# Parked attention rows: paired order with four reads per stack, or plain order with twelve

## The chip, the cores and the metric

The kernel runs on one core of one Trainium2 chip. The metric is the device time of one execution in microseconds (us); less is better. A profiled execution gives a trace, and all durations below come from the one profiled execution of the kernel before.

## The reference

Input x has 4 sequences of 512 tokens, 256 wide. Two layers follow one another, each an attention and a feed-forward part, each part with a residual and a layer norm:

```python
x = _layernorm(x + _L0_attn_ref(x, wq, wk, wv, wo, bern_u))   # 16 heads of 16, rope, keys 0..50 and 256..511 only
x = _layernorm(x + _L0_ffn_ref(x, ...))                       # 32 experts, 8 chosen per token
x = _layernorm(x + _L1_attn_ref(x, wq, bq, wk, bk, ...))      # 16 heads of 16, all 512 keys
x = _layernorm(x + _L1_ffn_ref(x, ...))                       # 1024 wide, integer weights with scales
```

All of it is float32. The kernel multiplies on TensorE in a reduced format, so q and k are each cut into a high part (`st_hi`) and a low part (`st_lo`), whose sum is the float32 value.

## The kernel before

TensorE (PE), VectorE (DVE), ScalarE (ACT), GpSimd (POOL) and SyncE (SP) each run a program of their own; semaphores tie them. SP issues every DMA, in the order of its program. The order of the work in an attention layer is a list of steps (`attention_plan`), which every engine walks through, taking from each step its own share.

For each of the four sequences b the steps that matter here are these.

- **chunk** (with rope also **turn** and **clamp**), j = 0 to 3: 128 rows of q or k for 8 heads, 512 tokens wide. `j // 2` is the half (heads 0 to 7 or 8 to 15), `j % 2` says q or k. PE multiplies (line 1191), the parts `st_hi` and `st_lo` are made by ACT (lines 652 and 685) and by DVE or POOL (933, 579).
- SP then stores both parts to a DRAM tensor `park` (line 495). The order it has there is made so that the read is simple: for each half and for q or k there are two blocks o (even and odd heads), and in each block three copies s (high, low, high for q; high, high, low for k) of 64 rows. A chunk takes 4 stores of 64 partitions; in the first layer k takes 8, since only the columns of the keys in use are stored, in two pieces (51 and 256 columns).
- **stack** (b, half): SP waits until q and k of that half are in DRAM (line 502) and reads them into `qs` and `ks` (line 507). Four reads, each of 48 partitions by 4 heads, bring the three copies of 16 rows under one another: partitions 0 to 47 for even heads and 64 to 111 for odd heads. Each partition's 4 heads lie next to one another in DRAM, so the read of q, and in the second layer of k, is one piece of 8 KB for each partition.
- **max** (b, 0 to 63): PE multiplies q and k of one head and one block of queries (line 1234; it waits for the stack of its half at units 0 and 32), DVE takes the row maximum (993).
- **shift** (b, half): the maxima are turned (1241), copied (ACT, 678), sent through DRAM (`park_m`, SP lines 511 and 513) into one more partition of `qs`. **score** (1253), the exponential (ACT 693) and **pv** (1268) follow.

For a chunk to come out of PE with the rows where the stores want them, the columns of wq and wk are put in another order on the chip: `w0_raw` and `w1_raw` are loaded, and ACT copies them into `w0` and `w1` column by column (`pair_columns`, line 636), four copies at the start and two in the expert part. The first products wait for these copies (`w_paired`). The tables that go by the same rows (`rope`, `hmask`, `bqk`) are loaded in four pieces, every fourth partition each.

Semaphores count what has landed: `L.parked` the stores of a chunk, `L.stacked` the reads of a half (16 each, `STACK_N` reads), `ld_w0`, `ld_rope`, `ld_gate` and `ld_w1` the loads. The buffers `st_hi` and `st_lo` are two each, so a chunk also waits until the stores of the chunk two before have landed.

Of the kernel before, what the change touches and what calls it, by code (L numbers as in the profile page):

```python
# [21 lines left out]
P = 128  # L22
B, T, D = 4, 512, 256
KD = D // P
NT = T // P
H, HD = 16, 16
# [139 lines left out]
def build(nc, x_nat_d, x_t_d, w0_d, w1_d, wr_d, bern_d, alpha_d, moe_d, sel_d, bqk_d, bv_d, bo_d,  # L166
# [5 lines left out]
    with ctx:  # L172
# [52 lines left out]
        w0_raw = place("w0_raw", [P, 4, KD, D], f32, at=top[0] - 4 * P_RING * T)  # L225
# [6 lines left out]
        w1_raw = place("w1_raw", [P, 2, KD, D], f32, at=top[0] - 4 * 4 * T)  # L232
# [76 lines left out]
        park = nc.dram_tensor("park", (2, 2, 2, 2, 3, P // 2, T), f32).ap()  # L309
# [12 lines left out]
        ld_rope, ld_gate, w_paired = sem("ld_rope"), sem("ld_gate"), sem("w_paired")  # L322
# [46 lines left out]
        STACK_N = 4  # L369
# [6 lines left out]
        def parked(L, c):  # L376

            return L.parked[c % 2], (128 if L.rope and c % 2 else 64) * (c // 2 + 1)
# [49 lines left out]
        MOE_SPLIT, MOE_LOGITS, MOE_CHOOSE, MOE_SPREAD, MOE_PARK, MOE_PAIR = 3, 5, 6, 8, 12, 24  # L428
# [5 lines left out]
        def _(sp):  # L434
            for b in range(B):
                sp.dma_start(x_t[:, :, b * T:(b + 1) * T],
                             x_t_d[:, b * T:(b + 1) * T].rearrange("(k p) t -> p k t", p=P)).then_inc(ld_x[b], 16)
                if b == 0:
                    sp.dma_start(w0_raw[:], w0_d[:, 0:4]).then_inc(ld_w0, 16)
                    for p in range(4):  # L440
                        sp.dma_start(rope[p:P:4], rope_d[32 * p:32 * p + 32]).then_inc(ld_rope, 16)
                    sp.dma_start(w0[:, 4:6], w0_d[:, 4:6]).then_inc(ld_gate, 16)
                if b == 1:
                    for p in range(4):
                        sp.dma_start(hmask[p:P:4], hmask_d[32 * p:32 * p + 32]).then_inc(ld_gate, 16)
                    for dst, src in ((bmask, bmask_d), (tailm, tail_d), (bern, bern_d), (ident, ident_d)):
                        sp.dma_start(dst[:], src).then_inc(ld_gate, 16)
            sp.dma_start(x_nat[:], x_nat_d.rearrange("(n p) d -> p n d", p=P)).then_inc(ld_nat, 16)
            for dst, src in ((wr, wr_d), (gsc, gsc_d), (usc, usc_d), (iota, iota_d)):
# [24 lines left out]
            def attention(L):  # L474
                for kind, b, j in L.plan:
# [7 lines left out]
                    if kind == ("clamp" if L.rope else "chunk"):  # L483
# [6 lines left out]
                        for part, first, end, by in ((st_hi, 0, 2 - which, 2 - which), (st_lo, 1 + which, 1 + which, 1)):  # L490
                            copies = (end - first) // by + 1
                            for o in range(2):
                                for to, at, n in cuts:
                                    rows = part[c % 2][o * P // 2:(o + 1) * P // 2, None, at:at + n].bitcast(f32)
                                    sp.dma_start(park[b % 2, which, half, o, first:end + 1:by, :, to:to + n].rearrange("s m t -> m s t"),  # L495
                                                 rows.to_broadcast([P // 2, copies, n])).then_inc(L.parked[c % 2], 16)
                    if kind == "stack":
# [23 lines left out]
            for u in range(GROUPS * B * G_CH):  # L521
# [3 lines left out]
                if u == MOE_PARK:  # L525
                    sp.wait_ge(ln_done, B)
                    sp.dma_start(w1_raw[:], w1_d[:, 0:2]).then_inc(ld_w1, 16)
# [927 lines left out]
```

## Time and profile before

| | |
|---|---|
| time, median of 3 runs | 1338.51 us (1335.09 to 1342.71) |
| profiled execution: time | 1337.62 us |
| profiled execution: span of the instructions | 1335.8 us |
| PE busy | 87% of the span |
| DVE, ACT, POOL busy | 61%, 36%, 13% |
| DMA | 94.91 MB |
| first attention and routing | to about 427 us |
| experts | about 427 to 865 us |
| second attention | about 867 to 1190 us |
| second feed-forward | from about 1190 us |

Busy time is what an engine spent on its instructions. SP has no busy time in that table, as it only issues; its work is seen in the timeline and in the chain, as "SPq". The chain of waits is followed back from the last instruction: it names at each moment the work that the end waited for. A DMA in the chain stands with the time from its issue to the landing.

### The profile page before, as it was taken

Reading aid. Unit: us, or ns where it says so; the run is one execution under the profiler, and the core shown is the slowest. Engines: PE = TensorE matmul, PEld = TensorE weight load, DVE = VectorE, ACT = ScalarE, POOL = GpSimd, SP = SyncE. Lnnn points to the kernel's source line nnn. Section 1 sums busy time; section 2 is a strip of 40 time slices with the busy share of each in tenths; the row PEclk is TensorE's granted clock in tenths of the full one; section 3 lists DMA queues with packets and bytes.
Section 4 is the critical chain, followed back from the end, with each engine's and each line's share of the span. In section 5 each row is a group of like instructions: output and inputs, shape, how many; then the busy total and the mean of one; then the engine's idle time right before and its main releaser. Section 6 shows DMA issues by size and latency. Waiting matters only on the chain.

```text
span 1335.8 us, 16253 instructions
## 1 busy us (share of the span) xinstructions
PE 1161.4 (87%) x5872; PEld 753.9 (56%) x5872; DVE 821.3 (61%) x1674; ACT 483.8 (36%) x872; POOL 178.0 (13%) x121
## 2 busy tenths in 40 slices
PE   4589988989966899999999999667899999889996
PEld 1243333434435688888888888533344443368885
DVE  3556657564765857666656656536688887544444
ACT  2015543545422323222222222110666666742221
POOL 5412131120111101101101100140001010110000
PEclk9678987987757999999999999775899999999998
DMA  7524151331011142232132111066054634000000
GB/s 229 116 58 92 44 111 29 77 53 37 2 39 58 42 143 92 63 99 94 62 99 92 63 64 56 0 152 132 26 120 96 122 85 129 2 0 17 13 4 32
DMA packets 49472, 94.91 MB, mean 71 GB/s; under 512 B 11600, under 2 KB 22384, under 8 KB 45808
## 3 DMA queue, kind: packets, MB, share of 16 engines
q1 hardware_dynamic: 49392, 93.87, 27.4%
q8 instruction: 47, 0.77, 0.2%
q14 instruction: 33, 0.27, 0.1%
HBM read 68.57 MB, written 25.27 MB: 70 GB/s over the span
## 4 chain that ended last, share of the span: by engine, by line
PE 66%; DVE 18%; DMA 5%; issue 3%; ACT 3%; POOL 3%; SPq 2%; DVEq 0%; POOLq 0%; ACTq 0%
PE bank L1306 23%; PE bank L1315 13%; PE bank L1253 7%; PE bank L1268 6%; PE bank L1191 5%; DVE mx L993 3%; PE bank L1234 3%; DMA ks<-park 3%; PE bank L1297 2%; DVE stats L791 2%; SPq L495 1%; PE bank L1218 1%; ACT probs L693 1%; DMA park<-st_lo 1%; PE bank L1278 1%
## 5 line engine op out<-in xcount | busy, mean ns | idle before, releaser
L993 DVE TENSOR_REDUCE mx<-bank 128x1 f32<-128x307 f32 (+1 forms) x512 | 269.5, 574 | 85.1 <-PE bank L1234 84.3
L693 ACT ACTIVATE probs<-bank 128x512 f32<-128x512 f32 (+1 forms) x448 | 243.9, 593 | 170.9 <-PE bank L1253 170.4
L1234 PE MATMUL bank<-ks,qs 48*128 48x308 f32 (+1 forms) x512 | 201.5, 476 | 41.9 <-DVE mx L993 31.9
L1253 PE MATMUL bank<-qs,ks 64*128 64x512 f32 (+1 forms) x448 | 174.1, 490 | 20.4 <-ACT probs L693 16.4
L1253 PEld LDWEIGHTS bank<-qs,ks 64*128 64x128 f32 (+1 forms) x448 | 71.4, 188 | 185.5 <-ACT probs L693 128.5
L741 ACT ACTIVATE silu<-bank 128x512 f32<-128x512 f32 x96 | 57.4, 598 | 280.5 <-PE bank L1306 280.5
L1306 PE MATMUL bank<-x_th,m_hi 128*128 128x512 f32 x384 | 152.5, 397 | 6.7 <-DVE prod L1058 6.7
L1306 PE MATMUL bank<-x_th,m_lo 128*128 128x512 f32 x384 | 151.7, 395 | 0.0
L1306 PE MATMUL bank<-x_tl,m_hi 128*128 128x512 f32 x384 | 150.4, 392 | 0.0
L1058 DVE TENSOR_TENSOR prod<-bank,silu 128x512 f32<-128x512 f32 x96 | 66.2, 690 | 123.4 <-PE bank L1306 123.4
L1234 PEld LDWEIGHTS bank<-ks,qs 48*128 48x128 f32 x512 | 92.6, 211 | 82.9 <-DVE mx L993 62.3
L1268 PE MATMUL bank<-probs,v_aug 128*32 128x512 f32 (+1 forms) x896 | 130.6, 657 | 2.4 <-ACT probs L693 2.4
L1315 PE MATMUL bank<-m_hi,h_hi 128*128 128x256 f32 x384 | 111.5, 290 | 22.7 <-DVE h_lo L1070 22.7
L1191 PE MATMUL bank<-x_t,w 128*128 128x512 f32 x192 | 108.1, 701 | 15.3 <-DVE x_t L914 14.6
L1315 PE MATMUL bank<-m_hi,h_lo 128*128 128x256 f32 x384 | 110.6, 288 | 0.0
L1315 PE MATMUL bank<-m_lo,h_hi 128*128 128x256 f32 x384 | 110.5, 288 | 0.0
L1064 DVE TENSOR_TENSOR hid<-prod,c_wide 128x512 f32<-128x512 f32 x96 | 91.0, 948 | 19.4 <-DVE prod L1058 19.3
L1315 PEld LDWEIGHTS bank<-m_hi,h_hi 128*128 128x128 f32 x384 | 75.1, 196 | 31.1 <-DVE h_lo L1070 27.1
L556 POOL TENSOR_TENSOR m_lo<-m_raw,m_hi 128x2304 fp32r<-128x2304 f32 x8 | 41.1, 5140 | 326.9 <-DVE m_hi L872 326.9
L1306 PEld LDWEIGHTS bank<-x_th,m_hi 128*128 128x128 f32 x384 | 73.4, 191 | 19.9 <-DVE prod L1058 7.1
L1306 PEld LDWEIGHTS bank<-x_tl,m_hi 128*128 128x128 f32 x384 | 72.8, 190 | 16.1
L1306 PEld LDWEIGHTS bank<-x_th,m_lo 128*128 128x128 f32 x384 | 73.2, 191 | 11.6
(167 smaller groups left out, 1686.6 us busy)
## 6 DMA issues: line engine op xcount, KB each, us to landing
park<-st_hi SPq DMA_DIRECT2D x48, 256.0 KB, 3.5
qs<-park SPq DMA_DIRECT2D x32, 384.0 KB, 5.6
c_wide<-park_c SPq DMA_DIRECT2D x64, 192.0 KB, 2.8
m_raw<-in_moe SPq DMA_DIRECT2D x8, 1152.0 KB, 6.3
c_wide<-park_c SPq DMA_DIRECT2D x64, 128.0 KB, 2.8
park<-st_lo SPq DMA_DIRECT2D x48, 128.0 KB, 3.4
ks<-park SPq DMA_DIRECT2D x16, 384.0 KB, 9.8
c_wide<-park_c SPq DMA_DIRECT2D x64, 64.0 KB, 2.7
```

What stands on the lines that cost most here:

```text
L556: nc.gpsimd.tensor_tensor(m_lo[n % 2][:], m_raw[n % 2][:], m_hi[n % 2][:].bitcast(f32), ALU.subtract).then_inc(moe.w_lo, 1)
L693: nc.scalar.activation(probs[0:n, s % P_RING, :], score_b[s % SCORE_N][0:n, :], ACT.Exp, scale=HD ** -0.5).then_inc(L.exp_done, 1)
L741: nc.scalar.activation(silu[u % 2][:], gate_b[u % 2][:], ACT.Silu).then_inc(moe.silu_done, 1)
L993: V.reduce_max(mx[:, par, qt, h:h + 1], max_b[n % MAX_N][:, first:], AX).then_inc(L.max_done, 1)
L1058: V.tensor_tensor(prod[u % 2][:], up_b[u % 2][:], silu[u % 2][:], ALU.mult).then_inc(moe.prod_done, 1)
L1064: V.tensor_tensor(hid[u % 2][:], prod[u % 2][:], c_wide[u % CSLOTS][:], ALU.mult).then_inc(moe.hid_done, 1)
L1191: last = mm(o[:], w[:, k, cols], x_t[:, k, xs], start=(k == 0), stop=(k == KD - 1))
L1234: mm(max_b[n % MAX_N][:, first:], qs[b % 2][rows, h // 2, qt * P:(qt + 1) * P], ks[b % 2][rows, h // 2, first:], start=True, stop=True).th ...
L1253: mm(score_b[s % SCORE_N][0:n, :], ks[b % 2][rows, h // 2, at:at + n], qs[b % 2][rows, h // 2, :], start=True, stop=True).then_inc(L.score ...
L1268: last = mm(pv_b[32 * i:32 * i + 32, :], v_aug[b % 2][0:n, kc, 4 * quad + i, :], probs[0:n, s % P_RING, :], start=(kc == 0), stop=(kc == L ...
L1306: last = mm(o, w[:, k_cols(k)], x[:, k, xs], start=(i == 0), stop=(i == len(terms) - 1))
L1315: last = mm(o, h[:, qs_], w, start=(first and i == 0 and q % 2 == 0), stop=(final and i == 2), skip_group_check=True)
```

## The change

The rows are parked in plain order, as they come out of the product with the weights as given. The DRAM tensor holds for each part (high, low) and for q and k its 256 rows of 512. A chunk takes 2 stores of 128 partitions (4 for k of the first layer), each part is stored once. A stack takes twelve reads of 16 partitions by 4 heads: for q and for k, for each of three copies, for even and odd heads. The column copies on ACT and the raw weight tiles are gone; `w0` and `w1` are loaded by one DMA each, `rope`, `hmask` and `bqk` too. `rope` and the tables of the gate now stand right behind `w0`, ahead of the second quarter of x, and the first products wait for all seven of these loads.

```diff
-        park = nc.dram_tensor("park", (2, 2, 2, 2, 3, P // 2, T), f32).ap()
+        park = nc.dram_tensor("park", (2, 2, 2, D, T), f32).ap()
...
-        STACK_N = 4
+        STACK_N = 12
...
-                    sp.dma_start(w0_raw[:], w0_d[:, 0:4]).then_inc(ld_w0, 16)
-                    for p in range(4):
-                        sp.dma_start(rope[p:P:4], rope_d[32 * p:32 * p + 32]).then_inc(ld_rope, 16)
-                    sp.dma_start(w0[:, 4:6], w0_d[:, 4:6]).then_inc(ld_gate, 16)
...
+                    sp.dma_start(w0[:], w0_d).then_inc(ld_w0, 16)
+                    for dst, src in ((rope, rope_d), (hmask, hmask_d), (bmask, bmask_d), (tailm, tail_d), (bern, bern_d),
+                                     (ident, ident_d)):
+                        sp.dma_start(dst[:], src).then_inc(ld_w0, 16)
...
-                        for part, first, end, by in ((st_hi, 0, 2 - which, 2 - which), (st_lo, 1 + which, 1 + which, 1)):
-                            copies = (end - first) // by + 1
-                            for o in range(2):
-                                for to, at, n in cuts:
-                                    rows = part[c % 2][o * P // 2:(o + 1) * P // 2, None, at:at + n].bitcast(f32)
-                                    sp.dma_start(park[b % 2, which, half, o, first:end + 1:by, :, to:to + n].rearrange("s m t -> m s t"),
-                                                 rows.to_broadcast([P // 2, copies, n])).then_inc(L.parked[c % 2], 16)
+                        for i, part in enumerate((st_hi, st_lo)):
+                            for to, at, n in cuts:
+                                sp.dma_start(park[b % 2, i, which, half * P:(half + 1) * P, to:to + n],
+                                             part[c % 2][:, at:at + n].bitcast(f32)).then_inc(L.parked[c % 2], 16)
...
-                        for which, stacks in enumerate((qs, ks)):
-                            first = L.col_at[0] if which else 0
-                            for o in range(2):
-                                rows = park[b % 2, which, j, o].rearrange("s (r p) t -> (s r) p t", p=4)
-                                sp.dma_start(stacks[b % 2][64 * o:64 * o + 3 * HD, 4 * j:4 * j + 4, first:].bitcast(f32),
-                                             rows[:, :, first:]).then_inc(L.stacked[j], 16)
+                        for which, (stacks, order) in enumerate(((qs, (0, 1, 0)), (ks, (0, 0, 1)))):
+                            for seg, i in enumerate(order):
+                                heads = park[b % 2, i, which, j * P:(j + 1) * P, :].rearrange("(p o r) t -> o r p t", o=2, r=HD)
+                                for odd in range(2):
+                                    at = 64 * odd + HD * seg
+                                    first = L.col_at[0] if which else 0
+                                    sp.dma_start(stacks[b % 2][at:at + HD, 4 * j:4 * j + 4, first:].bitcast(f32),
+                                                 heads[odd][:, :, first:]).then_inc(L.stacked[j], 16)
...
-            act.wait_ge(ld_w0, 16)
-            for i in range(4):
-                pair_columns(w0, w0_raw, i)
...
-                if u == MOE_PAIR:
-                    act.wait_ge(ld_w1, 16 * 9)
-                    for i in range(2):
-                        pair_columns(w1, w1_raw, i)
...
-                            if b == 0 and j < 2:
-                                pe.wait_ge(w_paired, 2 * j + 1 + (kind == "turn"))
+                            if b == 0 and j == 0:
+                                pe.wait_ge(ld_w0, 16 * 7)
```

SP's order at the first q chunk, the first k chunk and the first stack of the first layer, before (L495 are the stores, L507 the reads; partitions x columns, or partitions x heads x columns):

```order
L495 DMA park<-st_hi_82 64x2x512 x2
L495 DMA park<-st_lo_84 64x512 x2
L495 DMA park<-st_hi_83 64x2x51
L495 DMA park<-st_hi_83 64x2x256
L495 DMA park<-st_hi_83 64x2x51
L495 DMA park<-st_hi_83 64x2x256
L495 DMA park<-st_lo_85 64x51
L495 DMA park<-st_lo_85 64x256
L495 DMA park<-st_lo_85 64x51
L495 DMA park<-st_lo_85 64x256
L507 DMA qs_74<-park 48x2048 x2
L507 DMA ks_75<-park 48x4x307 x2
```

The same place in the changed kernel (L484 are the stores, L498 the reads):

```order
L484 DMA park<-st_hi_81 128x512
L484 DMA park<-st_lo_83 128x512
L484 DMA park<-st_hi_82 128x51
L484 DMA park<-st_hi_82 128x256
L484 DMA park<-st_lo_84 128x51
L484 DMA park<-st_lo_84 128x256
L498 DMA qs_74<-park 16x4x512 x6
L498 DMA ks_75<-park 16x4x307 x6
```

Twelve stores became six and four reads became twelve.

SP's first loads, before (w_51 is w0):

```order
L436 DMA x_t<-in_x_t 128x2x512
L439 DMA w_raw<-in_w 128x2048
L441 DMA rope<-in_rope 32x1024 x4
L442 DMA w_51<-in_w 128x1024
L436 DMA x_t<-in_x_t 128x2x512
L445 DMA hmask<-in_hmask 32x32 x4
L447 DMA bmask<-in_bmask 16x256
L447 DMA tailm<-in_tail 16x256
L447 DMA bern<-in_bern 16x1
L447 DMA ident<-in_ident 128x128
```

And in the changed kernel:

```order
L433 DMA x_t<-in_x_t 128x2x512
L436 DMA w_51<-in_w 128x3072
L439 DMA rope<-in_rope 128x1024
L439 DMA hmask<-in_hmask 128x32
L439 DMA bmask<-in_bmask 16x256
L439 DMA tailm<-in_tail 16x256
L439 DMA bern<-in_bern 16x1
L439 DMA ident<-in_ident 128x128
L433 DMA x_t<-in_x_t 128x2x512 x3
```

The second quarter of x now comes behind all tables; the first quarter is still first.

## Rows read from the trace of the kernel before

**Rows 1.** Timeline at the start: start us, us, engine, line, tiles, [idle before <-releaser]
```profile
7.97 4.08 ACT L636 ACTIVATE w<-w_raw 128x512 f32<-128x512 f32 x4 [5.97 <-DMA w_raw<-in_w]
...
14.55 1.19 PE L1191 MATMUL bank<-x_t,w 128*128 128x512 f32 x1 [14.55 <-DVE x_t L914]
...
33.23 0.43 DVE L928 TENSOR_SCALAR roped<-rot 128x512 f32<-128x512 f32 x1 [1.87 <-POOL rot L574]
34.80 0.63 ACT L685 ACTIVATE st_hi<-roped 128x512 fp32r<-128x512 f32 x1 [4.22 <-DMA park<-st_lo]
```

**Rows 2.** Chain of waits, first layer, stack (2, 0): start us, us, what
```profile
159.51 0.60 SPq L495
...
164.03 2.05 DMA park<-st_lo
...
166.13 0.33 SPq L507
...
167.60 8.12 DMA ks<-park
```

**Rows 3.** Chain of waits, second layer, from the first stores to the first shift
```profile
878.57 0.60 SPq L495
...
880.63 3.13 DMA park<-st_lo
...
883.81 0.31 SPq L507
...
885.10 10.50 DMA ks<-park
...
926.39 7.39 DMA park_m<-nm_t
```

**Rows 4.** Timeline, DVE at the start of the second layer
```profile
877.34 0.14 DVE L938 COPY gate_s<-bern 16x1 f32<-16x1 f32 x1
```

**Rows 5.** Waits of the whole run: waiter <- releaser: us in total, times, longest us
```profile
PE bank L1234 <- DMA ks<-park: 8.7, 4, 6.8
```

**Rows 6.** DMA issues: xcount, KB each, us to landing; first stack of layer two, read by read
```profile
qs<-park SPq DMA_DIRECT2D x1, 384.0 KB, 4.6
qs<-park SPq DMA_DIRECT2D x1, 384.0 KB, 6.6
ks<-park SPq DMA_DIRECT2D x1, 384.0 KB, 8.5
ks<-park SPq DMA_DIRECT2D x1, 384.0 KB, 10.5
```

**Rows 7.** DMA issues, whole run: k reads of the first layer, stores of the result
```profile
ks<-park SPq DMA_DIRECT2D x16, 230.2 KB, 7.9
out_y<-y SPq DMA_DIRECT2D x4, 512.0 KB, 2.9
```

**Rows 8.** SP's time for one issue of a result's store: ns min/median/max
```profile
L541 SPq DMA_DIRECT2D out_y<-y x4: 372/384/410, 1230.9 to 1332.5; - x4
```

**Rows 9.** Windows: engines' busy us (x), PEclk, DMA share, GB/s; stack reads, then weight loads
```profile
886.00:893.00 7.00, 2.40 (x15) 1.72 (x13) 0.88 (x3) 1.20 (x2) 0.00 (x0) 0.89 1.02 165
6.60:9.20 2.60, 0.00 (x0) 0.00 (x0) 2.30 (x3) 1.23 (x2) 1.50 (x2) 1.00 1.02 412
```

**Rows 10.** Timeline, layer two: SP begins stacks (1,1), (2,0), (2,1); PE first uses each
```profile
972.73 0.78 SPq L507 DMA_DIRECT2D qs<-park  x2
985.64 0.73 PE L1234 MATMUL bank<-ks,qs 48*128 48x512 f32 x2
...
1001.74 0.77 SPq L507 DMA_DIRECT2D qs<-park  x2
1015.20 0.73 PE L1234 MATMUL bank<-ks,qs 48*128 48x512 f32 x2
...
1035.77 0.77 SPq L507 DMA_DIRECT2D qs<-park  x2
1048.62 0.73 PE L1234 MATMUL bank<-ks,qs 48*128 48x512 f32 x2
```

More of the change, by code:

```diff
@@ L224, in build @@
         probs = place("probs", [P, P_RING, T], f32)
-        w0_raw = place("w0_raw", [P, 4, KD, D], f32, at=top[0] - 4 * P_RING * T)
         v_aug = [place(f"v_aug{i}", [P, NT, H, 32], f32) for i in range(2)]
@@ L231, in build @@
         roped = [place(f"roped{i}", [P, T], f32) for i in range(4)]
-        w1_raw = place("w1_raw", [P, 2, KD, D], f32, at=top[0] - 4 * 4 * T)
         rot = place("rot", [P, 2, T], f32)
@@ L321, in build @@
         ld_w0, ld_w1, ld_nat, ld_rest = sem("ld_w0"), sem("ld_w1"), sem("ld_nat"), sem("ld_rest")
-        ld_rope, ld_gate, w_paired = sem("ld_rope"), sem("ld_gate"), sem("w_paired")
         pool_chain = sem("pool_chain")
@@ L376, in parked @@
         def parked(L, c):
-            return L.parked[c % 2], (128 if L.rope and c % 2 else 64) * (c // 2 + 1)
+            return L.parked[c % 2], (64 if L.rope and c % 2 else 32) * (c // 2 + 1)
         moe = Phase()
@@ L426, in build @@
         spread_b = [bank[2], bank[3], bank[2], side_b]
-        MOE_SPLIT, MOE_LOGITS, MOE_CHOOSE, MOE_SPREAD, MOE_PARK, MOE_PAIR = 3, 5, 6, 8, 12, 24
+        MOE_SPLIT, MOE_LOGITS, MOE_CHOOSE, MOE_SPREAD, MOE_PARK = 3, 5, 6, 8, 12
         FFN_SPLIT = 10
@@ L438, in _ @@
                 if b == 0:
-                    sp.dma_start(w0_raw[:], w0_d[:, 0:4]).then_inc(ld_w0, 16)
-                    for p in range(4):
-                        sp.dma_start(rope[p:P:4], rope_d[32 * p:32 * p + 32]).then_inc(ld_rope, 16)
-                    sp.dma_start(w0[:, 4:6], w0_d[:, 4:6]).then_inc(ld_gate, 16)
[L443 to L447, printed above, removed]
+                    sp.dma_start(w0[:], w0_d).then_inc(ld_w0, 16)
+                    for dst, src in ((rope, rope_d), (hmask, hmask_d), (bmask, bmask_d), (tailm, tail_d), (bern, bern_d),
+                                     (ident, ident_d)):
+                        sp.dma_start(dst[:], src).then_inc(ld_w0, 16)
             sp.dma_start(x_nat[:], x_nat_d.rearrange("(n p) d -> p n d", p=P)).then_inc(ld_nat, 16)
-            for dst, src in ((wr, wr_d), (gsc, gsc_d), (usc, usc_d), (iota, iota_d)):
+            for dst, src in ((wr, wr_d), (bqk, bqk_d), (gsc, gsc_d), (usc, usc_d), (iota, iota_d)):
                 sp.dma_start(dst[:], src).then_inc(ld_rest, 16)
@@ L526, in _ @@
                     sp.wait_ge(ln_done, B)
-                    sp.dma_start(w1_raw[:], w1_d[:, 0:2]).then_inc(ld_w1, 16)
-                    sp.dma_start(w1[:, 2:4], w1_d[:, 2:4]).then_inc(ld_w1, 16)
+                    sp.dma_start(w1[:], w1_d).then_inc(ld_w1, 16)
                     for dst, src in ((bv, bv_d), (bo, bo_d), (dsc, dsc_d)):
                         sp.dma_start(dst[:], src.partition_broadcast(P)).then_inc(ld_w1, 16)
-                    for p in range(4):
-                        sp.dma_start(bqk[p:P:4], bqk_d[32 * p:32 * p + 32]).then_inc(ld_w1, 16)
                 if u % (B * G_CH) == B * G_CH - 1 and u // (B * G_CH) + 2 < GROUPS:
@@ L631, in spread @@
                 nc.scalar.activation(c_t[blk % 3][:], spread_b[blk][0:E_N, :], ACT.Copy).then_inc(moe.ct_done, 1)
-            def pair_columns(to, raw, i):
-                act_in = raw[:, i].rearrange("q k (c p u) -> q (k c) u p", c=2, p=4)
-                nc.scalar.activation(to[:, i].rearrange("q k (c u p) -> q (k c) u p", c=2, p=4), act_in, ACT.Copy) \
-                    .then_inc(w_paired, 1)
             def attention(L):
@@ L889, in attention @@
                         if L.rope and b == 0 and j == 0:
-                            dve.wait_ge(ld_rest, 16 * 5)
+                            dve.wait_ge(ld_rest, 16 * 6)
                             link(V.tensor_copy(wrh[:], wr[:]))
@@ L918, in attention @@
                         if b == 0 and j == 0:
-                            dve.wait_ge(ld_rope, 16 * 4)
+                            dve.wait_ge(ld_w0, 16 * 7)
                         if i == 0 and 4 * b + j:
@@ L942, in attention @@
                         dve.wait_ge(L.split_done, 4 * b + 4)
-                        if b == 0:
-                            dve.wait_ge(ld_gate, 16 * 9)
                         for c in range(KD):
@@ L1072, in _ @@
             dve.wait_ge(ln_done, 2 * B)
-            dve.wait_ge(ld_w1, 16 * 9)
+            dve.wait_ge(ld_w1, 64)
             attention(L1)
@@ L1203, in attention @@
                         o = claim(L.use[step])
-                        if b == 0:
-                            pe.wait_ge(ld_gate, 16 * 9)
                         for k in range(KD):
@@ L1356, in _ @@
             pe.wait_ge(ln_done, 2 * B)
-            pe.wait_ge(ld_w1, 16 * 9)
-            pe.wait_ge(w_paired, 6)
+            pe.wait_ge(ld_w1, 64)
             attention(L1)
```

## The prediction

> **What bounds the kernel now.** I read the chain of waits first. It runs mostly over TensorE, but at a few places over DMAs: there the way of q and k through DRAM sets the end. At stack (2, 0) of the first layer [rows 2] the k stores are issued from 159.51 on, the last one at 164.03 lands 2.05 us later, the reads begin at 166.13 and the last lands at 167.60 + 8.12 = 175.72. So the stores take 166.1 - 159.5 = 6.6 us and the reads 9.6 us. At the start of the second layer [rows 3] the stores take 883.76 - 878.57 = 5.2 us and the reads 895.60 - 883.81 = 11.8 us, and later the store of the maxima (926.39) needs 7.39 us, as it stands behind the reads of the next stack on the same queue. Then I read who waits for these reads: TensorE, four times, 8.7 us in all, the longest 6.8 [rows 5]. The reader should see two different prices there: what quicker reads can give back is at most those 8.7 us and a part of the shift's wait, while slower reads cost their whole delay at each such place.
>
> The reads are not slow for want of DMA engines. From 886 to 893 us only stack reads run: the DMA share is 1.02, so every engine is taken up all the time, and they move 165 GB/s. From 6.6 to 9.2 us the same engines move weights and the rope table at 412 GB/s, also at 1.02 [rows 9]. The four reads land in equal steps, at 888.4, 890.8, 893.1 and 895.6 [rows 3, 6], their issues about 0.4 us apart from 883.81 to 885.10: 2.4 us for each 384 KB, after a first delay of 4.6 - 2.4 = 2.2 us. What differs from the weight loads is the target, 48 neighbouring partitions in place of 128. In the rope load there are only 32 partitions, but every fourth one; so I hold neighbours, not few partitions, to be what holds the engines up.
>
> **The change, part by part.**
>
> *Column copies on ACT.* Four copies, 4.08 us, end at 12.05. The first product starts at 14.55 and waits for DVE's repaired x [rows 1]. Nothing is won. Without DVE's work as a cover they would cost up to their 4.08 us, and their removal would win that. The two copies in the expert part, about 2 us of ACT, lie beside TensorE's work there; nothing.
>
> *First loads.* Before, x, w, rope and the rest of w are, by their shapes, 2.5 MB ahead of the second quarter of x; after, the same bytes stand there, and small tables besides. At 412 GB/s 2.5 MB take 6.4 us, with the first delay well under the 14.55 at which x is ready. Nothing; the bound upwards is what the tables would need beyond that.
>
> *Stores of a chunk.* In the first layer k goes from eight issues of 0.60 us [rows 2] to four, for which I take 0.38 us, as the stores of the result have, also from 128 partitions [rows 8], up to 0.60. The last is issued after 1.2 to 1.8 us and lands 2.05 us later, 3.3 to 3.9 us in all against 6.6: I take 3.0 us won. In the second layer a chunk has two issues; 0.4 us and then 2.9 us to landing, which 512 KB from 128 partitions need [rows 7], make 3.3 to 3.6 us against 5.2: I take 1.6 us. At the start of the second layer the k chunk is ready at 877.48 [rows 4], but SP is busy with the q stores until 878.57 [rows 3]; two issues in place of four end that: 1.1 us more. At the start of the first layer ACT waits with the fourth chunk for the stores of the second until 34.80, though DVE was ready at 33.66 [rows 1]: 1.1 us won.
>
> *Reads of a stack.* The same bytes, but twelve reads of 128 KB, each to 16 neighbouring partitions. Such a read is not in the trace. SP's issues, 0.38 to 0.60 us each [rows 2, 8], take 4.5 to 7.2 us and hide behind the transfers if one transfer takes longer than that. From below, a read takes a third of the 2.4 us, 0.8 us, if the rate stays 165 GB/s (lower still, if the engines come near 412 GB/s; see the rivals). From above it takes the whole 2.4 us, if each partition's 8 KB need that time however many neighbours there are. I take 1.2 us. It is nearer to the lower end, since the bytes are a third; it is not that end, since the same 16 engines now crowd on a third of the neighbours, and crowding is what made 165 of 412. It is an estimate between two bounds, and the weakest number here. The k reads of the first layer carry 230.2 of 384 KB [rows 7], so 0.7 us. A stack then takes 2.2 + 12 x 1.2 = 16.6 us in the second layer and 2.2 + 6 x 1.2 + 6 x 0.7 = 13.6 us in the first. Against 11.8 and 9.6 that is 4.8 and 4.0 us more.
>
> The Trainium skill's page "SBUF — State Buffer", section "Door 1: The DMA port swizzle (why `[64,N]` ≈ `[32,N]`)", has a price of its own: partitions 0 to 15 reach 4 of 16 ports, and of partitions 0 to 47 the busiest ports hold 8, so a read to 16 would take half the time of a read to 48, 1.2 us, and the sum would be the same; no run here shows a read to 16 yet.
>
> *The sum.* Stores and reads together: second layer +4.8 - 1.6 = +3.2 us for each stack, first layer +4.0 - 3.0 = +1.0 us, and each counts as far as it goes beyond what the stack had to spare.
> - First layer: stacks (2, 0) and (3, 0) had nothing to spare, 2 x 1.0 = +2.0; the start -1.1.
> - Second layer, first stack: +3.2 - 1.1 = +2.1. Shift behind the reads of stack (1, 0): +3.2.
> - Stacks (1, 1), (2, 0), (2, 1): with 11.8 us for the reads they land at 984.5, 1013.5 and 1047.6, and TensorE comes to them at 985.64, 1015.20 and 1048.62 [rows 10]. They had 1.1, 1.7 and 1.0 us: +2.1, +1.5, +2.2. Stack (3, 1) had nothing, one of the four waits: +3.2.
>
> In all 2.0 - 1.1 + 2.1 + 3.2 + 2.1 + 1.5 + 2.2 + 3.2 = +15.2 us. The profiled execution took 1337.62 us, 0.9 below the median of the three runs; with the sum 1352.8, say **1353 us**, slower by 1.1%. SP stays 3 to 5 us longer in a stack; behind it stand the stores of the next chunk, which would queue behind the reads' bytes anyway.
>
> **The rivals.** About 0.5%, 6.7 us, is what a measurement of this kernel can tell from no change. The sum crosses zero at about 1.0 us for a read, so that one number decides.
>
> *The reads keep their rate* (0.8 us each). For: their bytes and engines are the same. Then the second layer's stack takes 11.8 us as now and the first layer's 9.9. Only the stores' gain is left: -2.7 at the start of the second layer, -1.6 at the shift, and the other three waits of TensorE, 1.9 us in all [rows 5], vanish; -1.1 at the start. -7.3: about 1330 us.
>
> *The reads get quicker, and the kernel faster.* Mechanism: even and odd heads alternate, read by read, between the two halves of the partitions; if the engines drift apart, some write to one half while others write to the other, and crowd less. Then SP's issues set the pace, 0.5 us: 11 x 0.5 + 2.2 + 0.3 = 8.0 us for a stack, 3.8 less. It decides at the two waits that have most to give: -6.5 at the first stack of the second layer (6.8 were waited), at most -5.4 at the shift, -1.9 at the others, -1.1: about 1323 us. It becomes a gain from 1.0 us for a read downwards. Against it: the four reads of now alternate between the halves as well, and land in equal steps of 2.4 us, with no gain from it [rows 6]. The Trainium skill's page "DMA: Bandwidth & Descriptors", section "Why a DMA increments its semaphore by 16 and not by 1", says that an outermost size of 16 is spread over all 16 engines, which is what this rival needs. By that rule the trace disagrees in part: all engines were taken up at 165 GB/s.
>
> *Each read still needs 2.4 us.* For: time may go by the bytes of a partition. A stack would take 31 us, 17.6 more than now in the second layer after the stores' gain, and 12.6 in the first; at the same places some 140 us: about 1478 us. Against: a transfer of a third of the bytes on the same engines.
>
> *The change does not do what it says*, because some other wait (the shift, DVE's maxima) ends last at most places: about 1337 us. The chain names the DMAs, so I give it little.
>
> **How the numbers follow.** Forecast, a read over 1.0 us and well under 2.4: 0.60. Rate kept: 0.20, mostly within the bound, as 1330 is at its edge. Quicker reads: 0.13. 2.4 us: 0.03. No effect: 0.04. Faster by over 0.5%: 0.13 + 0.04 of the rate's 0.20 = 0.17. Same: 0.16 + 0.04 + 0.05 for a forecast that comes in small = 0.25. Slower: 0.55 + 0.03 = 0.58. The range leaves out the quicker reads and the 2.4 us; it reaches from the kept rate, 1330, to a read of 1.35 us, which adds 0.15 x 12 = 1.8 us at six places of the second layer and 1.4 at two of the first, some 14 us: 1367 us. The forecast's own range is 1342 to 1367.
>
> **What would show it.** Right: the twelve reads land in steps of about 1.2 us for q, the last about 16 us after the first issue in the second layer; TensorE's wait for `ks` from `park` grows from 8.7 to over 20 us, at more than four places; GB/s in a stack's stretch falls to near 110 at a DMA share near 1; the stores land within 3.3 to 3.9 us; the first product stays at about 14.5 us. Wrong: reads in steps of 0.8 us or less, or a first product that is held back by the tables, or new waits at the shift that the reads don't explain.

## The result and the profile after

The changed kernel takes 1330.68 us (median of 8 runs, 1327.39 to 1334.47) beside 1338.32 for the kernel before in the same comparison: a ratio of 0.9934, 95% interval 0.9916 to 0.9952. It is faster by 0.7%; the forecast was 1353 and slower. The profiled execution took 1330.84 us.

The waits of the whole run, for `park` (in us: total, times, longest), stand against [rows 5]:

```profile
PE bank L1205 <- DMA ks<-park: 9.2, 1, 9.2
...
PE bank L1224 <- DMA qs<-park_m: 2.5, 1, 2.5
```

The four waits have become one. That one is longer than its predecessor (9.2 against 6.8), but not because the data came later: TensorE came earlier. Quicker stores also free `st_hi` and `st_lo` sooner. In the second attention ACT waited 6.6 us for these buffers before and 3.0 after (waits, before and then after), and TensorE's products of v behind ACT's work waited 2.71 and 1.27 us before, 0.23 and 0.21 after:

```profile
ACT st_hi L652 <- DMA park<-st_lo: 6.6, 2, 4.0
```
```profile
ACT st_hi L634 <- DMA park<-st_lo: 3.0, 2, 1.5
```

The chain of waits at this place, the first stack of the second layer, stands against [rows 3]:

```profile
871.02 0.32 SPq L484
871.38 2.36 DMA park<-st_lo
873.74 0.02 SPq L491
873.79 0.33 SPq L498
...
879.88 8.10 DMA ks<-park
...
918.90 6.69 DMA park_m<-nm_t
```

From the first k store to the last landing are 873.74 - 871.02 = 2.7 us (before 5.2), from the first read to the last landing 879.88 + 8.10 - 873.79 = 14.2 us (before 11.8). What the stores won, 2.5 us, the reads gave back, 2.4. This stack is the slowest of the second layer's eight: they take 12.8 to 14.2 us from the first issue to the last landing, where the kernel before took 11.1 to 12.3. The store of the maxima, which stands behind the next stack's reads, takes 6.69 where it took 7.39.

Read by read (DMA issues: KB each, us from issue to landing), the first and last read of this stack, then the last of stack (2, 0) in the first layer:

```profile
qs<-park SPq DMA_DIRECT2D x1, 128.0 KB, 3.0
...
ks<-park SPq DMA_DIRECT2D x1, 128.0 KB, 8.1
...
ks<-park SPq DMA_DIRECT2D x1, 76.8 KB, 5.3
```

The first lands 3.0 us after its issue, the other eleven within 873.79 + 3.0 = 876.8 and 887.98: **1.02 us for a read** of 128 KB. In the eight stacks of the second layer it is 0.90 to 1.02 us. In the window below the engines are taken up, and move less than the 165 GB/s of [rows 9] (stretch, length, busy us of PE, PEld, DVE, ACT, POOL, PEclk, DMA share, GB/s):

```profile
876.50:887.00 10.50, 1.87 (x12) 1.27 (x10) 0.76 (x2) 1.20 (x2) 1.91 (x2) 0.75 1.05 131
```

At stack (2, 0) of the first layer, SP's timeline (start, us, line, tiles) stands against [rows 2]:

```profile
159.73 0.80 SPq L484 DMA_DIRECT2D park<-st_hi  x2
160.57 0.93 SPq L484 DMA_DIRECT2D park<-st_lo  x2
162.92 2.66 SPq L498 DMA_DIRECT2D qs<-park  x6
165.62 2.77 SPq L498 DMA_DIRECT2D ks<-park  x6
```

The k stores take 162.9 - 159.7 = 3.2 us (before 6.6). The twelfth issue ends at 165.62 + 2.77 = 168.39 and took 0.43, so it began at 167.96 and landed at 167.96 + 5.3 = 173.3: 10.3 us for the reads (before 9.6). The six k reads there land 0.48 us apart.

At the start the first product waits as long as before, and ACT's fourth chunk now waits for DVE and no longer for stores [rows 1] (timelines of PE and ACT):

```profile
14.53 2.05 PE L1164 MATMUL bank<-x_t,w 128*128 128x512 f32 x2 [14.53 <-DVE x_t L889]
...
33.97 0.63 ACT L667 ACTIVATE st_hi<-roped 128x512 fp32r<-128x512 f32 x1 [3.18 <-DVE roped L903]
```

Where the time went is read from three windows whose bounds are the first expert product and the first products of second attention and second feed-forward. Before:

```profile
0.00:413.04 413.04, 327.43 (x1356) 151.21 (x1357) 241.29 (x660) 151.82 (x284) 92.50 (x70) 0.81 0.31 73
413.04:869.84 456.80, 418.31 (x2351) 365.01 (x2349) 292.39 (x475) 118.44 (x204) 50.19 (x22) 0.97 0.23 74
869.84:1183.21 313.37, 279.25 (x1392) 118.97 (x1393) 217.05 (x401) 173.24 (x318) 26.90 (x19) 0.92 0.41 92
```

After:

```profile
0.00:406.08 406.08, 321.07 (x1357) 148.39 (x1357) 240.48 (x660) 147.25 (x280) 92.58 (x70) 0.82 0.30 66
406.08:863.22 457.14, 418.72 (x2350) 365.06 (x2349) 292.16 (x475) 116.33 (x202) 50.20 (x22) 0.97 0.23 74
863.22:1175.91 312.69, 280.51 (x1392) 119.10 (x1393) 217.04 (x401) 173.15 (x318) 26.92 (x19) 0.91 0.40 79
```

The second attention is the same (313.4 and 312.7); the forecast had put +14.3 there. The first attention with the routing is 7.0 us shorter; the forecast had +0.9. Of these 7.0 us 6.4 are TensorE's busy time (327.4 to 321.1) at the same products, so mostly granted clock; the idle time is 85.6 and 85.0. One place shows it, four products of one chunk, half as fast in one trace as in the other, at a granted clock of 0.50 (1.2 GHz) and 1.00 (2.4 GHz); in both chains the same products stand ahead of them, with waits of about the same length (windows, before and then after):

```profile
230.63:234.34 3.71, 3.71 (x7) 1.17 (x6) 0.52 (x2) 0.00 (x0) 0.00 (x0) 0.50 0.42 133
```
```profile
228.21:230.12 1.91, 1.91 (x6) 0.67 (x6) 0.69 (x2) 0.11 (x1) 0.00 (x0) 1.00 0.00 0
```

### The profile page after: what moved, and what is told of

It is laid out like the page before. It is cut to its first block, busy times and chain, and to the rows that moved or that the text cites. A ratio compares the mean times of both kernels' runs of the same rounds, so it can differ in the third digit from the quotient of the medians.

```text
span 1328.5 us, 16280 instructions
## 1 busy us (share of the span) xinstructions
PE 1156.7 (87%) x5872; PEld 751.2 (57%) x5872; DVE 820.2 (62%) x1674; ACT 477.0 (36%) x866; POOL 178.1 (13%) x121
## 2 busy tenths in 40 slices
DMA packets 51601, 87.35 MB, mean 66 GB/s; under 512 B 11169, under 2 KB 20929, under 8 KB 50113
## 4 chain that ended last, share of the span: by engine, by line
PE 70%; DVE 18%; issue 3%; ACT 3%; POOL 3%; DMA 2%; SPq 0%; DVEq 0%; POOLq 0%; ACTq 0%
PE bank L1277 23%; PE bank L1286 13%; PE bank L1224 7%; PE bank L1239 7%; PE bank L1164 6%; DVE mx L966 4%; PE bank L1205 3%; PE bank L1268 2%; PE bank L1189 2%; DVE stats L766 2%; ACT probs L675 1%; PE bank L1249 1%; DVE x_nat L775 1%; PE bank L1111 1%; DVE h_lo L1043 1%
## 5 line engine op out<-in xcount | busy, mean ns | idle before, releaser
L1164 PE MATMUL bank<-x_t,w 128*128 128x512 f32 x192 | 108.1, 701 | 15.3 <-DVE x_t L889 14.5
L1277 PEld LDWEIGHTS bank<-x_th,m_lo 128*128 128x128 f32 x384 | 73.5, 191 | 11.8
```

The costliest lines, as they stand in the source:

```text
L1164: last = mm(o[:], w[:, k, cols], x_t[:, k, xs], start=(k == 0), stop=(k == KD - 1))
L1277: last = mm(o, w[:, k_cols(k)], x[:, k, xs], start=(i == 0), stop=(i == len(terms) - 1))
```

## The experiments

**The theory** after the result: the wide stores win more than was taken (3.4 us in the first layer, 2.5 in the second, for 3.0 and 1.6), and a read to 16 neighbouring partitions costs less (1.0 us for 1.2). **Rivals**: the alternation of even and odd halves quickens the reads; the column copies or the loads gave the gain; the bytes stored, a third fewer, gave it; all of it is clock. Every kernel below computes the whole reference.

| kernel | time, us | ratio to before (95%) | first part / second attention of the profiled run, us | PE busy in the first part |
|---|---|---|---|---|
| before | 1338.3 | | 413.0 / 313.4 | 327.4 |
| after | 1330.7 | 0.9934 (0.9916 to 0.9952) | 406.1 / 312.7 | 321.1 |
| e1, before with reads split | 1358.1 | 1.0148 (1.0119 to 1.0177) | 419.1 / 327.6 | 327.6 |
| e2, after with half stores | 1345.1 | 1.0046 (1.0018 to 1.0074) | 418.5 / 317.0 | 331.1 |
| e3, one half first | 1330.2 | 0.9954 (0.9929 to 0.9979) | 405.9 / 308.9 | 322.6 |
| e4, every fourth partition | 1321.1 | 0.9868 (0.9840 to 0.9896) | 406.6 / 306.5 | 320.9 |
| e5, wide stores, two rows outermost | 1574.3 | 1.1793 (1.1755 to 1.1832) | | |
| e6, half stores in layer one | 1341.4 | 1.0027 (0.9997 to 1.0057) | 415.4 / 313.7 | 328.0 |
| e7, copies kept | 1332.6 | 0.9967 (0.9938 to 0.9995) | 420.6 / 312.7 | 339.5 |
| e8, every third partition | 1324.0 | 0.9913 (0.9881 to 0.9945) | 406.1 / 306.3 | 321.1 |
| e9, before with wide stores | 1327.5 | 0.9926 (0.9895 to 0.9957) | 408.9 / 310.0 | 326.8 |
| e10, both halves in a read | 1317.9 | 0.9846 (0.9818 to 0.9874) | 400.2 / 302.3 | 314.8 |

### e1: the reads alone

```diff
-                                sp.dma_start(stacks[b % 2][64 * o:64 * o + 3 * HD, 4 * j:4 * j + 4, first:].bitcast(f32),
-                                             rows[:, :, first:]).then_inc(L.stacked[j], 16)
+                                for seg in range(3):
+                                    at = 64 * o + HD * seg
+                                    sp.dma_start(stacks[b % 2][at:at + HD, 4 * j:4 * j + 4, first:].bitcast(f32),
+                                                 rows[HD * seg:HD * seg + HD, :, first:]).then_inc(L.stacked[j], 16)
```

> The kernel before, with each read of 48 partitions issued as three reads of 16 neighbouring partitions (12 reads per stack), all else as before: paired order, stores of 64 partitions, pieces of 8 KB. Theory 'crowding' (the time of a read goes by how many neighbouring partitions it goes to): reads land in steps of 1.0 us as in the changed kernel, a second-layer stack takes 13 to 14 us in place of 11.8, the stores stay at 5 to 6.6 us, and the time is about 7 us above before (some 1345), which would also show that the change's gain lies in the stores. Rival 'pieces' (the 2 KB pieces make the changed kernel's reads what they are): steps of 0.8 us or less, the same 11.8 us for a stack, and no change from before.

20 us slower; six waits for stacks instead of four, and the shift waits longer:

```profile
PE bank L1236 <- DMA ks<-park: 18.4, 6, 8.8
...
PE bank L1255 <- DMA qs<-park_m: 5.9, 1, 5.9
```

The first and the last read of layer two's first stack, in e1's chain:

```profile
889.66 0.31 SPq L509
...
894.65 8.79 DMA ks<-park
```

So smaller reads to 16 neighbours are slower, also with pieces of 8 KB: 894.65 + 8.79 - 889.66 = 13.8 us against 11.8. With the old stores in place this costs +14.3 us in the second attention, by coincidence what the forecast had for reads and stores together. The expectation for the whole was 7 us; 20 were measured.

### e2 and e6: the stores alone, made narrow again

```diff
-                            for to, at, n in cuts:
-                                sp.dma_start(park[b % 2, i, which, half * P:(half + 1) * P, to:to + n],
-                                             part[c % 2][:, at:at + n].bitcast(f32)).then_inc(L.parked[c % 2], 16)
+                            for o in range(2):
+                                for to, at, n in cuts:
+                                    row = half * P + o * P // 2
+                                    sp.dma_start(park[b % 2, i, which, row:row + P // 2, to:to + n],
+                                                 part[c % 2][o * P // 2:(o + 1) * P // 2, at:at + n].bitcast(f32)) \
+                                        .then_inc(L.parked[c % 2], 16)
```

(In e6 the halves are made with `size = P // 2 if L.rope else P`, in the first layer alone.)

> The changed kernel with each store cut into two of 64 partitions (4 per chunk, 8 for k of the first layer), same bytes, plain order. Theory 'stores' (the gain comes from fewer issues of stores): stores of a chunk take about 1.2 us more in the second layer and 2.4 us more for k in the first, and the time rises by 3 to 6 us above the changed kernel (1334 to 1337). Rival 'bytes' (the gain comes from storing a third fewer bytes): stores longer by under 0.5 us and the time as in the changed kernel, 1331.

> The changed kernel with the stores cut in halves in the first layer alone. Theory (the first layer's stores count for much more than TensorE's named waits, since TensorE's granted clock falls there after idle time): about 12 of the 14 us that halving both layers cost, about 1342 us, with TensorE's busy time some 9 us above the 1156.7 of the changed kernel at the same number of products. Rival (the second layer's first stack and shift pay): about +3, 1334, busy time unchanged.

e2 is 14 us slower than the changed kernel, more than expected. SP's timeline of e2, the k chunk of the second layer's first stack and the reads behind it:

```profile
883.62 1.24 SPq L486 DMA_DIRECT2D park<-st_hi  x2
884.89 1.24 SPq L486 DMA_DIRECT2D park<-st_lo  x2
888.00 1.26 SPq L501 DMA_DIRECT2D qs<-park  x3
```

Four issues of 0.6 us and the landing make 4.4 us where two made 2.7. An issue from 64 partitions takes longer (0.6) than one from 128 (0.32 to 0.43). e6 lies between, 10 us above the changed kernel, so most of the 14 us come from the first layer's stores. Its waits for stacks rose from 9.2 to 13.1 us in all and TensorE's busy time by 7.3: the stores' delay and the granted clock together. The rival (+3) is out. So is the rival of the bytes: e2 moves 87.36 MB, like the changed kernel (87.35), and is slow; e9, below, moves 94.89, like the kernel before (94.91), and is fast.

### e3, e4, e8: where the rows of a read land

e3 does all reads to one half of the partitions and then those to the other; e4 and e8 spread the 16 rows of a read:

```diff
-                            for seg, i in enumerate(order):
...
-                                for odd in range(2):
+                            for odd in range(2):
+                                for seg, i in enumerate(order):
```
```diff
-                                    at = 64 * odd + HD * seg
+                                    at = 64 * odd + seg
...
-                                    sp.dma_start(stacks[b % 2][at:at + HD, 4 * j:4 * j + 4, first:].bitcast(f32),
+                                    sp.dma_start(stacks[b % 2][at:64 * odd + 64:4, 4 * j:4 * j + 4, first:].bitcast(f32),
```

(e4; in e8 the slice is `at:64 * odd + 3 * HD:3`. In e4 and e10 the row of the maxima moves to partition 63 of each half, and the products for the maxima take 63 rows.)

> The changed kernel with the order of the twelve reads changed: for q and for k first the three reads to partitions 0 to 47, then the three to 64 to 111. Theory 'drift' (reads that alternate between the halves overlap a little, which is why a step is 1.0 and not 1.2 us): steps grow to 1.2 us, a second-layer stack takes 16 us, and the time rises by 8 to 15 us. Rival 'no overlap' (a step is 1.0 us whatever read comes next): steps and time as in the changed kernel, 1331.

> The changed kernel with the 16 rows of a read put on every fourth partition (64 x odd + copy + 4 x row) in place of 16 neighbours; the shift's row is partition 63 and 127, and the maxima multiply 63 rows in place of 48. Theory 'crowding': a read no longer goes to neighbours and takes 0.6 us or less, so that SP's issues of 0.43 us nearly set the pace; a stack takes 8 to 10 us, TensorE's wait for the first stack of the second layer falls from 9.2 to about 5 us, and the time falls by 6 to 10 us, to about 1323. Rival 'pieces': steps stay at 1.0 us and the time at 1331.

> The changed kernel with a read's 16 rows on every third partition instead of neighbours or every fourth. Theory (it is how many rows fall on the same neighbourhood of partitions that sets a read's time): between the two, steps of 0.75 to 0.9 us for q and 11 to 12 us for a stack of the second layer; 1322 to 1328 us. Rival 1 (any gap is enough): steps of 0.64 at SP's pace as with every fourth, 1321. Rival 2 (every fourth won for the rows of the maxima or the shift, not for the spread): steps of 1.0 as with neighbours, 1331.

e3 is the changed kernel's equal in time. If the alternation of halves helped, e3 would be slower; its stacks of the second layer take 12.0 to 13.7 us, and its second attention is 3.8 us shorter in the profiled run. That rival falls. e4 is faster than both kernels. Its chain at the second layer's first stack, and a window in it:

```profile
879.18 0.59 SPq L498
879.82 0.60 SPq L498
...
882.37 2.79 DMA ks<-park
```
```profile
876.00:884.00 8.00, 2.99 (x16) 2.26 (x16) 1.48 (x5) 1.20 (x2) 2.97 (x2) 0.90 0.62 183
```

Most reads land 2.5 to 3.0 us after their issue, the last like the first: the reads no longer queue up (two in the middle took 3.6 and 4.0, at one SP issue of 1.56 us). The DMA share is 0.62 instead of 1.05 at 183 instead of 131 GB/s, and SP's issue, 0.6 us for spread rows instead of 0.43, sets the pace. The stack takes 882.37 + 2.79 - 874.41 = 10.8 us, where 8 to 10 were expected, as the issues had been put at 0.43. The same rows, bytes and count as in the changed kernel, only other partitions: **neighbours hold the engines up.** The Trainium skill ("SBUF — State Buffer", section "Door 1: The DMA port swizzle (why `[64,N]` ≈ `[32,N]`)") says that bits 2 to 4 of a partition's number choose one of eight clusters and bit 6 one of its two ports; 16 neighbours then reach 4 ports with four rows each, every fourth of a half 8 ports with two rows each, so, as an estimate from that page, half the time. The trace agrees roughly: the engines' share fell from 1.05 at 131 GB/s to 0.62 at 183, which is 0.42 of the engines' time for each byte.

e8, every third, should have lain between. Its window does:

```profile
876.00:884.00 8.00, 2.35 (x14) 1.68 (x12) 0.83 (x3) 1.19 (x2) 2.39 (x2) 0.86 0.72 197
```

The share is 0.72. In this stack the q reads land 0.73 to 0.76 us apart, at the lower edge of the 0.75 to 0.9 expected and above SP's pace of 0.64; over the eight stacks of the second layer a step is 0.67 to 0.79 us, in e4 0.65 to 0.75. So the difference is there, but small beside SP's pace, and the times of e4 and e8 can't be told apart (1321.1 and 1324.0, overlapping intervals). e8 leaves the row of the maxima where it was, and its second attention takes 306.3 us like e4's 306.5 (312.7 in the changed kernel), so that e4's gain there doesn't come from that row.

### e5 and e9: the stores alone, made wide

```diff
-                            copies = (end - first) // by + 1
-                            for o in range(2):
+                            for m in range(first, end + 1, by):
...
-                                    sp.dma_start(park[b % 2, which, half, o, first:end + 1:by, :, to:to + n].rearrange("s m t -> m s t"),
-                                                 rows.to_broadcast([P // 2, copies, n])).then_inc(L.parked[c % 2], 16)
+                                    sp.dma_start(park[b % 2, which, half, :, m, :, to:to + n],
+                                                 part[c % 2][:, at:at + n].bitcast(f32)).then_inc(L.parked[c % 2], 16)
```

> The kernel before with its reads left as they were (four of 48 partitions) and only the stores made wide: each of the three copies of a chunk goes in one store of 128 partitions (two for k in the first layer) instead of two of 64; the same bytes. Theory (the stores give the gain): the last landing of a chunk comes after about 3.2 us in the second layer (5.0 to 5.2 before) and 4.7 in the first layer's k (6.6), about 1.9 us won at each; since halving the changed kernel's stores (1.5 and 3.3 us) cost 14 us in all, this gives 8 to 12: 1327 to 1331 us. Rival 1 (a store's time counts only where TensorE was named as waiting for the reads): 3 to 5 us, about 1334. Rival 2 (the gain came from the start, the column copies and loads): 1338.

236 us slower, which no theory had. A window of e5 in which only stores run, and the last store of a chunk in its chain:

```profile
34.00:50.00 16.00, 0.00 (x0) 0.00 (x0) 0.43 (x1) 0.63 (x1) 2.48 (x2) 0.60 0.13 48
```
```profile
1103.56 18.56 DMA park<-st_lo
```

The DMA share is 0.13, what two of 16 engines make when they are taken up all the time. The store's DRAM side has 2 blocks of 64 rows outermost. The Trainium skill ("DMA: Bandwidth & Descriptors", "Why a DMA increments its semaphore by 16 and not by 1") lets the number of engines be the largest up to 16 that divides the slowest dimension of both sides: here 2, and the trace agrees. e5 therefore says nothing on the width of stores. e9 has 128 rows outermost, with the rows of a chunk in the order r, odd, head:

```diff
-        park = nc.dram_tensor("park", (2, 2, 2, 2, 3, P // 2, T), f32).ap()
+        park = nc.dram_tensor("park", (2, 2, 2, 3, P, T), f32).ap()
...
-                                rows = park[b % 2, which, j, o].rearrange("s (r p) t -> (s r) p t", p=4)
+                                rows = park[b % 2, which, j].rearrange("m (r o p) t -> o (m r) p t", o=2, p=4)
```

> The kernel before with a chunk's 128 rows paired in the order r, odd, head (r outermost) in place of odd, r, head, so that a copy of a chunk is one store with 128 rows outermost and the reads keep their 48 partitions: three stores of 128 partitions for a chunk instead of four of 64 (six instead of eight for k in the first layer), the same bytes, the same four reads. The tables of the start come in eight loads instead of four, and ACT's copies in halves (both lay under DVE's work at the start). Theory (the time of the stores is what the change won): the last landing after 3.2 us in the second layer (5.0 to 5.2 before) and about 4.3 in the first layer's k (6.6), stacks still 11 to 12 us: 1325 to 1331 us. Rival 1 (stores count only at the named waits): 1334. Rival 2 (the stores are not what won): 1338 or more.

1327.5 us, as the theory had it. SP's timeline of e9 at the second layer's first stack, and the last read in its chain:

```profile
873.35 0.82 SPq L493 DMA_DIRECT2D park<-st_hi  x2
874.22 0.45 SPq L493 DMA_DIRECT2D park<-st_lo  x1
876.80 0.78 SPq L505 DMA_DIRECT2D qs<-park  x2
```
```profile
878.09 10.44 DMA ks<-park
```

Stores 876.80 - 873.35 = 3.4 us (5.2 before), reads 878.09 + 10.44 - 876.80 = 11.7 us, as before; at stack (2, 0) of the first layer the k stores take 4.1 us (6.6 before). So the stores alone win about 10 us by the ratio, with the column copies still there. The twelve reads of the changed kernel on top of wide stores cost 3 us or nothing that can be told (the intervals overlap); as the changed kernel also makes two stores of a chunk where e9 makes three, this is not the price of the reads alone.

### e7: the column copies kept

```diff
+            act.wait_ge(ld_gate, 16)
+            for i in range(4):
+                nc.scalar.activation(w0[:, i], w0_raw[:, i], ACT.Copy).then_inc(w_paired, 1)
```

> The changed kernel with ACT's copies of the weight columns kept (as plain copies from a raw buffer): four at the start, two in the expert part. The prediction put these at nothing: 1331 us, within 2, the first product still at 14.5. Rival (the copies or the order of the first loads gave part of the gain): up to 4 us more at the start, 1335, with the first product later than 14.5.

1332.6 us, and the first product still at 14.5: nothing that can be told from the changed kernel, as predicted. The profiled execution shows something else. It took 1345.29 us, 14 more than the changed kernel's, with the same wait of 9.1 us for a stack. Its first part:

```profile
0.00:420.61 420.61, 339.48 (x1356) 155.12 (x1357) 240.83 (x660) 149.44 (x284) 92.48 (x70) 0.77 0.28 63
```

TensorE's busy time is 18.4 us longer for the same products, at a mean granted clock of 0.77 instead of 0.82. The 12 executions of e7 range from 1326.73 to 1345.29. So the clock of the first part differs between executions of one kernel, by more than the change is worth; a difference of two profiles there is not one of two kernels. In the second attention the profiles of after and e7 agree within 0.1 us.

### e10: one read for both halves

```diff
-                                heads = park[b % 2, i, which, j * P:(j + 1) * P, :].rearrange("(p o r) t -> o r p t", o=2, r=HD)
...
+                                heads = park[b % 2, i, which, j * P:(j + 1) * P, :].rearrange("(p u) t -> u p t", u=2 * HD)
...
+                                sp.dma_start(stacks[b % 2][seg:P:4, 4 * j:4 * j + 4, first:].bitcast(f32),
+                                             heads[:, :, first:]).then_inc(L.stacked[j], 16)
```

> Every fourth partition again, but one read for both halves: 32 rows on every fourth of all 128 partitions, 256 KB, six reads for a stack instead of twelve. Theory (crowding sets a read's time, and with every fourth partition SP's issues do): six issues of 0.6 us, reads in steps of 0.6 to 0.7 us, a stack in 6 to 7.5 us against 9.7 to 10.8 with twelve reads; TensorE's wait at the second layer's first stack falls from 5.7 to 2 to 3, so 1316 to 1319 us. Rival (an issue takes as long again for twice the rows, or the engines need twice the time for twice the bytes): as with twelve reads, 1321.

1317.9 us, the fastest. Its chain at the second layer's first stack:

```profile
868.01 0.64 SPq L496
...
871.30 5.07 DMA ks<-park
```

Its first read (DMA issues) and its waits of TensorE for `park`:

```profile
qs<-park SPq DMA_DIRECT2D x1, 256.0 KB, 2.9
```
```profile
PE bank L1203 <- DMA ks<-park: 3.3, 1, 3.3
```

The stack takes 871.30 + 5.07 - 868.01 = 8.4 us, more than the 6 to 7.5 expected: the issues keep their 0.6 us, but after the first landing, 2.9 us from its issue, the other five take 8.4 - 2.9 = 5.5 us, 1.1 for each 256 KB. (The second layer's eight stacks take 7.6 to 8.9 us.) That is twice the bytes of a read of the changed kernel in about the same time. TensorE waits 3.3 us, at this place alone; 2 to 3 were expected.

## Why the prediction was wrong

**Right: the column copies and the first loads are worth nothing.** The first product stayed at 14.5, and e7 is level with the changed kernel.

**Right in mechanism, wrong in size: the reads.** This is the term that the sign hung on. Neighbours hold the engines up, the rate fell (131 GB/s, forecast near 110), and a stack became slower. But "I take 1.2 us" was 0.90 to 1.02 in the second layer, and 0.48 instead of 0.7 for the first layer's k at stack (2, 0), so that a stack took at most 14.2 instead of 16.6 us, and 10.3 instead of 13.6. The steps of 0.8 us or less that were to show it wrong did not come either; the measured price lies between. The text had said that the sum crosses zero at about 1.0 us: the whole sign hung on a number that no row showed. The price of 1.2 taken from the Trainium skill's page ("SBUF — State Buffer", "Door 1: The DMA port swizzle (why `[64,N]` ≈ `[32,N]`)"), half of the 2.4, was off in the same way; its mechanism held in e4. The prediction also says that the trace disagrees in part with the rule on 16 engines that it cites from the Trainium skill's page "DMA: Bandwidth & Descriptors", section "Why a DMA increments its semaphore by 16 and not by 1". It does not: a share of 1.02 is all 16 engines at work, as that rule has it; what did not come was the rival's quicker reads.

**The stores were mis-sized too.** They won 3.4 us in the first layer and 2.5 in the second, where 3.0 and 1.6 were taken. Their lower bounds, 3.3 us in both layers, were too high: measured 3.2 and 2.7. In the second layer the row taken for the landing was that of a 512 KB transfer, 2.9 us [rows 7]; the last store of 256 KB landed in 2.36.

**The sum with measured terms.** Second layer: +2.4 - 2.5 = about 0 for the first stack instead of +3.2, and less than that for the others, so the later places stay where they were (one wait is left of four), and only the 1.1 us of the freed SP remain: -1.1, measured -0.7. First layer: +0.7 - 3.4 = -2.7 instead of +1.0; the stacks' waits there vanish, 1.7 us in the trace of before (waits of PE from 0 to 413 us, below), and the start, where ACT's fourth chunk came at 33.97 instead of 34.80, gives 0.8: -2.5. In all -3.6, so 1337.6 - 3.6 = 1334.0 for a profiled execution of 1330.8. What is missing lies in the first part, -7.0 measured for these -2.5, where the granted clock moves by more than that between executions.

```profile
PE bank L1234 <- DMA ks<-park: 1.7, 2, 1.0
```

**A step may be missing: what a delay costs through the clock.** The sum counted waits, and took each product's duration as given. e6 puts the first layer's stores alone at about 10 us, where the named waits for stacks differ by 3.9. How the rest divides between chance and cause in the clock is not settled by these runs: the medians of e6 and the changed kernel differ, while single executions scatter (e6's from 1328 to 1347 us). That all of the gain is chance in the clock is excluded. The kernels with wide stores and those with half stores (e9 and the changed kernel, e2 and before) stand apart in the medians of many executions. And among executions with a like mean granted clock, 0.908 to 0.911, the kernel before has a median of 1335.2 us (19 executions), the changed one 1330.2 (6): about 5 of the 7.6 us are there at the same clock.

**The rival "the reads keep their rate"** named the right time, 1330, by luck: the reads did not keep it (0.8 us was forecast, 1.02 measured); the stores paid for them. **The rival of drifting halves** is refuted by e3.

**Two parts don't add.** In the second attention the split reads cost +14.3 us with the old stores (before to e1), and +2.7 with wide stores (e9 to after), no more than lies between the changed kernel and e3 (312.7 and 308.9). The likely reading, which no run of its own shows, is that quick stores made the slack in which slow reads disappear: six waits for stacks in e1, one in the changed kernel. The forecast had this in the form "as far as it goes beyond what the stack had to spare"; with net 0 for a stack instead of 3.2 the same rule gives no delay.

**A rival's sum.** The prediction puts the delays at "some 140 us" if a read needs 2.4 us; by its own terms, place by place, they come to about 125. Nothing else hung on it.

## What to carry to other kernels

When the sign of a forecast turns on one price that the trace doesn't have, give both signs a like chance, and price each transfer from a row of its own size. Try a DMA whose on-chip rows are spread over all partitions, with no small number outermost on either side (e5): here e10's six reads to every fourth partition took 8.4 us for what twelve reads to neighbours took 14.2 for. And when two steps stand in series before one wait, judge them together, since what one wins the other may spend unseen.

## What the runs showed of the hardware that was not expected

- A store with two blocks outermost ran as if on two engines: share 0.13, 48 GB/s, and 18.56 us to land for the last one queued (e5).
- SP's issue was quicker for 128 partitions (0.32 to 0.46 us) than for 64 (mostly 0.6), and quicker for 16 neighbours (0.43) than for 16 spread rows (0.6).
- TensorE's granted clock in the first part was 0.77 in one execution and 0.82 in another with the same waits, 18.4 us of busy time apart (e7 and after).
